# First attention: row 2's exponentials added by DMAs, one key sum a group, and maxima turned to rows on TensorE

### Which function is being tuned?

```python
q = jnp.einsum('bqd,hd->bqh', x, wq).reshape(B, Qlen, 32, 32)
k = jnp.einsum('bkd,hd->bkh', ctx, wk).reshape(B, Klen, 8, 32)
v = jnp.einsum('bkd,hd->bkh', ctx, wv).reshape(B, Klen, 8, 32)
k = jnp.repeat(k, 4, axis=1)      # 4 query heads use one key head
v = jnp.repeat(v, 4, axis=1)
scores = jnp.einsum('bhqd,bhkd->bhqk', q, k) / np.sqrt(32)
attn = jax.nn.softmax(scores, axis=-1)
out = jnp.einsum('bhqk,bhkd->bhqd', attn, v)
```

### What was edited?

- POOL adds rows 0 and 1 into `esum`. When row 2's exponentials are there, a DMA issued by POOL adds them to `esum`, one DMA of 128x1024 f32 for each head, with the DMA's own addition (`accum_op`). Then POOL adds row 3. PE multiplies `esum` with ones once a group, at tile 5 of the next group. The last group does as before. The rooms of rows 2 and 3 are free when the fold of row 2 and the addition of row 3 are done.
- The maxima (128x16) are transposed on PE into PSUM at tile 11 of the group before (the first ones among the query projections), DVE splits the 16x128 result into high and low part, and two DMAs put them into the two rows of the queries; DRAM is not used. To suit that, the maximum tiles take queries in contiguous runs of 128, where they took every fourth query.
- 46 maximum tiles, not 44, run ahead among the query projections, and the others are two places earlier.

```diff
-NE0 = 44
+NE0 = 46
...
+        nmr = [gh_more[0:R0 * TT, i * P:(i + 1) * P] for i in range(2)]
+        NM_BANK0 = 3
+        nm_bank = lambda g: NM_BANK0 if g == 0 else RB0
...
-            places = [2 * i + 12, 2 * i + 13]
+            places = [2 * i + NE0 - NI0, 2 * i + NE0 - NI0 + 1]
+        TURN0, TURN_AT = 5, 11
...
             def pack_max(g):
                 wait(nm_lo, g + 1)
-                sp.dma_start(max0s[g].rearrange("k (n t) -> n k t", t=TT), nmp[:, :, :].bitcast(F32)).then_inc(m_stored, 16)
-                wait(m_stored, (g + 1) * 16)
-                sp.dma_start(qp[NK0:NK0 + 2, g % 3, :, :].rearrange("r j n -> r (j n)").bitcast(F32),
-                             max0s[g].rearrange("(r j) n -> r (j n)", r=2)).then_inc(m_packed[g % 2], 16)
+                for r in range(2):
+                    sp.dma_start(qp[NK0 + r:NK0 + r + 1, g % 3, :, :].rearrange("r j (t n) -> r (j t) n", n=P).bitcast(F32),
+                                 nmr[r].bitcast(F32)).then_inc(m_packed[g % 2], 16)
...
-                pe.matmul(ps[:, item_bank(g, k), :], qp[0:NK0, g % 3, j, :].rearrange("p (n t) -> p t n", t=TT)[:, t, :],
+                pe.matmul(ps[:, item_bank(g, k), :], qp[0:NK0, g % 3, j, t * P:(t + 1) * P],
                           kp[0:NK0, g % 3, half * 512:(half + 1) * 512], start=True, stop=True).then_inc(s0_ready, 1)
...
+            def turn_max0(g):
+                if g == 0:
+                    wait_acc(A_Q0 + 1 + NM_BANK0)
+                pe.wait_ge(nm_found, g + 1)
+                pe.transpose(ps[0:R0 * TT, nm_bank(g), 0:P], nm0[:, :], ident[:, :]).then_inc(nm_turned, 1)
...
-            def pair_sums(g, p):
-                pe.wait_ge(pair_added, R0 * (pair0(g, p) + 1))
+            def key_sums(g):
+                pe.wait_ge(nm_lo, min(g + 2, KV0))
+                if g < KV0 - 1:
+                    pe.wait_ge(rows_added, R0 * (g + 1))
+                else:
+                    pe.wait_ge(pair_added, R0 * KV0)
...
-            PAIR_AT, LATE_AT = 13, 5
+            SUMS_AT, LAST_AT = 5, 13
...
+                    if i == TURN_AT and g + 1 < KV0:
+                        if g > 0:
+                            pe.wait_ge(row0_out, g)
+                        turn_max0(g + 1)
...
-                    if g < KV0 - 1 and i == PAIR_AT:
-                        pair_sums(g, 0)
-                    if g > 0 and i == LATE_AT:
-                        pair_sums(g - 1, 1)
-                    if g == KV0 - 1 and i == PAIR_AT:
-                        pair_sums(g, 0)
+                    if g > 0 and i == SUMS_AT:
+                        key_sums(g - 1)
+                    if g == KV0 - 1 and i == LAST_AT:
+                        key_sums(g)
...
                     sc.wait_ge(pv0_done, row + 1)
-                    if not direct0(*divmod(row, UT)):
-                        sc.wait_ge(pair_added, R0 * pair0(row // UT, row % UT // 2) + head + 1)
+                    before_g, u0 = divmod(row, UT)
+                    if u0 < 2:
+                        sc.wait_ge(pair_added, R0 * before_g + head + 1)
+                    elif u0 == 2 and before_g < KV0 - 1:
+                        sc.wait_ge(folded[head], 16 * (before_g + 1))
+                    elif before_g < KV0 - 1:
+                        sc.wait_ge(rows_added, R0 * before_g + head + 1)
...
-            def add_pair(g, p):
-                if pair0(g, p) > 0:
-                    po.wait_ge(pair_used, pair0(g, p))
+            def fold(g, j):
+                po.wait_ge(pair_added, R0 * g + j + 1)
+                po.wait_ge(exp0_done, chunk0(g, j, 2, 1) + 4)
+                po.dma_start(out=esum[:, j, :], in_=room0(g, j, 2), accum_op=ALU.add).then_inc(folded[j], 16)
+
+            def add_rows(g):
+                if g > 0:
+                    po.wait_ge(sums_used, g)
                     po.sem_inc(pool_steps, 1)
                 for j in range(R0):
-                    po.wait_ge(exp0_done, chunk0(g, j, 2 * p + 1, 1) + 4)
-                    po.tensor_tensor(esum[:, j, :], room0(g, j, 2 * p), room0(g, j, 2 * p + 1), ALU.add).then_inc(pair_added, 1)
+                    po.wait_ge(exp0_done, chunk0(g, j, 1, 1) + 4)
+                    po.tensor_tensor(esum[:, j, :], room0(g, j, 0), room0(g, j, 1), ALU.add).then_inc(pair_added, 1)
+                    if j > 0:
+                        fold(g, j - 1)
+                fold(g, R0 - 1)
+                for j in range(R0):
+                    po.wait_ge(folded[j], 16 * (g + 1))
+                    po.wait_ge(exp0_done, chunk0(g, j, 3, 1) + 4)
+                    po.tensor_tensor(esum[:, j, :], esum[:, j, :], room0(g, j, 3), ALU.add).then_inc(rows_added, 1)
...
-                high = nmp[:, 0:R0, :].rearrange("p j t -> p (j t)")
-                v.tensor_reduce(high, halves, X, ALU.max, negate=True).then_inc(nm_hi, 1)
                 v.tensor_reduce(nm0[:, :], halves, X, ALU.max, negate=True).then_inc(nm_found, 1)
+            def split_max0(g):
+                rows = ps[0:R0 * TT, nm_bank(g), 0:P]
+                if g > 0:
+                    v.wait_ge(m_packed[(g - 1) % 2], ((g - 1) // 2 + 1) * 32)
+                v.wait_ge(nm_turned, g + 1)
+                v.tensor_copy(nmr[0], rows).then_inc(nm_hi, 1)
                 v.wait_ge(nm_hi, g + 1)
                 v.sem_inc(dve_steps, 1)
-                v.wait_ge(nm_found, g + 1)
-                v.sem_inc(dve_steps, 1)
-                v.tensor_tensor(nmp[:, R0:2 * R0, :].rearrange("p j t -> p (j t)").bitcast(F32), nm0[:, :], high.bitcast(F32),
-                                ALU.subtract).then_inc(nm_lo, 1)
+                v.tensor_tensor(nmr[1], rows, nmr[0].bitcast(F32), ALU.subtract).then_inc(nm_lo, 1)
```

More of the change, by code:

```diff
@@ L208, in block_program @@
         sum0s = nc.dram_tensor("sum0s", [KV0, R0 * T], F32).ap()
-        max0s = nc.dram_tensor("max0s", [KV0, 2 * R0, T], F32).ap()
         inv0s = nc.dram_tensor("inv0s", [KV0, R0 * T], F32).ap()
@@ L255, in block_program @@
         nm0 = sb("nm0", [P, R0 * TT], F32)
-        nmp = sb("nmp", [P, 2 * R0, TT], F32R)
+        to_align = sb("to_align", [P, 2 * R0, TT], F32)
         sum0 = sb("sum0", [P, R0 * T // P], F32)
@@ L371, in block_program @@
         v0_copied = sem("v0_copied")
-        m_stored = sem("m_stored")
         m_packed = [sem(f"m_packed{i}") for i in range(2)]
@@ L377, in block_program @@
         mx0_done = sem("mx0_done")
+        nm_turned = sem("nm_turned")
         nm_hi = sem("nm_hi")
@@ L391, in block_program @@
         pair_added = sem("pair_added")
-        pair_used = sem("pair_used")
+        rows_added = sem("rows_added")
+        sums_used = sem("sums_used")
+        folded = [sem(f"folded{j}") for j in range(R0)]
         act0_done = sem("act0_done")
@@ L499, in room0 @@
             return more0[:, n - RX0, :] if n < RM0 else last0[:, :]
-        def pair0(g, p):
-            return 2 * g + p
         def direct0(g, u):
@@ L523, in early0 @@
             k = n - EARLY0
-            return [divmod(k, NI0)] if 0 <= k < NE0 else []
+            more = max(0, n + 3 - (KV0 - 2) * DC)
+            ks = [k] if more == 0 else [k + more - 1, k + more]
+            return [divmod(m, NI0) for m in ks if 0 <= m < NE0]
         ROUTER, ROUTED, LOW0, GATE0 = 0, 5, 6, 7
@@ L1005, in stream0 @@
                     max_scores0(g, k)
+                    if (g, k) == (1, TURN0):
+                        turn_max0(0)
+            def turn_max0(g):
[3 more added lines that the diff above has]
+                pe.transpose(ps[0:R0 * TT, nm_bank(g), 0:P], nm0[:, :], ident[:, :]).then_inc(nm_turned, 1)
             for g in range(KV0):
@@ L1029, in scores0 @@
                 if j == 0 and u == 0 and i == 0:
-                    pe.wait_ge(m_packed[g % 2], (g // 2 + 1) * 16)
+                    pe.wait_ge(m_packed[g % 2], (g // 2 + 1) * 32)
                 c, n = 2 * u + i, chunk0(g, j, u, i)
@@ L1063, in pv0 @@
                 mm.then_inc(pv0_done, 1)
-            def pair_sums(g, p):
-                pe.wait_ge(pair_added, R0 * (pair0(g, p) + 1))
-                if p == 0:
+            def key_sums(g):
[4 more added lines that the diff above has]
+                    pe.wait_ge(pair_added, R0 * KV0)
+                if g == 0:
                     pe.wait_ge(ones0_laid, 1)
-                    if g > 0:
-                        pe.wait_ge(row0_out, g)
+                else:
+                    pe.wait_ge(row0_out, g)
                 for i in range(2):
@@ L1074, in pair_sums @@
                         mm = pe.matmul(ps[strip(j), RB0, :], ones0[:, :], esum[:, j, i * T:(i + 1) * T],
-                                       start=p == 0 and i == 0, stop=p == 1 and i == 1, skip_group_check=True)
-                mm.then_inc(pair_used, 1)
-            PAIR_AT, LATE_AT = 13, 5
+                                       start=i == 0, stop=g < KV0 - 1 and i == 1, skip_group_check=True)
+                mm.then_inc(sums_used, 1)
+            SUMS_AT, LAST_AT = 5, 13
```

(11 more changed lines are left out.)

### What did one profiled run look like?

One profiled execution on the slowest core, in us unless ns is written; L12 is line 12 of the kernel. 1 busy time (PEld: TensorE's weight loads), 2 busy tenths in 40 slices (PEclk: granted clock), 3 DMA queues, 4 the chain that ended last, 5 costly groups with the idle time before them and its releaser, 6 DMA issues.

```text
span 878.5 us, 11811 instructions; the slowest of 8 cores (875.6 to 878.5 us)
## 1 busy us (share of the span) xinstructions
PE 853.8 (97%) x4382; PEld 644.6 (73%) x4382; DVE 450.7 (51%) x705; ACT 441.1 (50%) x715; POOL 484.2 (55%) x236
## 2 busy tenths in 40 slices
PE   6999999999999999999999999999999999999997
PEld 5898875555555436888788888887788888887775
DVE  2544886777777623771501604035555545556554
ACT  3252265666656674421412114348576775775651
POOL 4644365768676642532544223766275866854484
PEclk9999999999999999999999999999999999999999
DMA  7666232122211004632422125565635545654281
GB/s 184 204 171 176 75 79 56 27 46 68 69 43 30 14 19 141 193 107 62 143 82 85 50 73 166 170 221 130 164 117 179 169 124 161 177 136 114 72 197 56
DMA packets 71978, 99.94 MB, mean 114 GB/s; under 512 B 19904, under 2 KB 35520, under 8 KB 71904
## 3 DMA queue, kind: packets, MB, share of 16 engines
q1 hardware_dynamic: 71920, 99.18, 40.0%
HBM read 85.24 MB, written 7.62 MB: 106 GB/s over the span
## 4 chain that ended last, share of the span: by engine, by line
PE 86%; POOL 3%; DMA 3%; ACT 2%; issue 2%; DVE 2%; SPq 1%; ACTq 0%; DVEq 0%; POOLq 0%
PE ps L894 19%; PE ps L896 18%; PE ps L895 18%; PE ps L1000 8%; PE ps L1035 7%; PE ps L1056 6%; PE ps L1024 3%; PE ps L1074 3%; ACT e L1599 1%; PE ps L958 1%; DMA x<-in_x_in_dram 1%; POOL esum L1728 1%; DMA graw<-in_aw_dram 1%; DMA craw<-in_ctxT_dram 1%; POOL gl L1683 1%
## 5 line engine op out<-in xcount | busy, mean ns | idle before, releaser
L1683 POOL TENSOR_TENSOR gl<-graw,gh 128x1024 fp32r<-128x1024 f32 (+1 forms) x69 | 140.1, 2034 | 211.2 <-ACT gh L1405 211.1
L1894 DVE TENSOR_REDUCE half<-ps 128x1 f32<-128x512 f32 x256 | 161.1, 683 | 55.7 <-PE ps L1000 55.1
L1405 ACT ACTIVATE gh<-graw 128x1024 fp32r<-128x1024 f32 (+1 forms) x69 | 62.8, 910 | 180.0 <-PE ps L896 168.3
L1498 ACT ACTIVATE ex<-ps 128x512 f32<-128x512 f32 x176 | 92.3, 608 | 49.8 <-PE ps L1035 48.8
L1000 PE MATMUL ps<-kp,qp 96*128 96x512 f32 x256 | 109.6, 428 | 0.1
L1035 PE MATMUL ps<-qp,kp 98*128 98x512 f32 x256 | 102.8, 420 | 0.6 <-ACT ex L1498 0.6
L1815 DVE TENSOR_TENSOR pl<-ps,ph 128x512 fp32r<-128x512 f32 x96 | 65.3, 685 | 64.0 <-ACT ph L1405 64.0
L1000 PEld LDWEIGHTS ps<-kp,qp 96*128 96x128 f32 x256 | 79.2, 310 | 18.0 <-DVE half L1894 6.1
L1405 ACT ACTIVATE ph<-ps 128x512 fp32r<-128x512 f32 x96 | 56.8, 597 | 66.2 <-PE ps L1024 53.6
L2030 DVE TENSOR_REDUCE nmax<-ps 128x1 f32<-128x1536 f32 x32 | 56.2, 1758 | 52.9 <-PE ps L896 52.9
L1035 PEld LDWEIGHTS ps<-qp,kp 98*128 98x128 f32 x256 | 48.7, 193 | 42.1 <-issue 21.8
(11 more groups left out here) (306 smaller groups left out, 2048.9 us busy)
## 6 DMA issues: line engine op xcount, KB each, us to landing
graw<-in_wo_dram SPq DMA_DIRECT2D x24, 512.0 KB, 4.6
graw<-in_wq_dram SPq DMA_DIRECT2D x22, 512.0 KB, 4.4
craw<-in_ctxT_dram SPq DMA_DIRECT2D x15, 512.0 KB, 4.7
graw<-in_w_kv_dram SPq DMA_DIRECT2D x24, 256.0 KB, 2.9
x<-in_wq_dram SPq DMA_DIRECT2D x9, 512.0 KB, 4.1
graw_more<-in_wq_dram SPq DMA_DIRECT2D x9, 512.0 KB, 5.2
qp<-qh SPq DMA_DIRECT2D x64, 64.0 KB, 2.0
graw<-in_wbase_dram SPq DMA_DIRECT2D x8, 512.0 KB, 3.5
```

The lines of the kernel that those rows point to most:

```text
L1405: return sc.activation(o, i, ACT.Copy, scale=scale)
L1498: sc.activation(room0(g, j, u)[:, i * T:(i + 1) * T], ps[:, st_bank(c), :], ACT.Exp).then_inc(exp0_done, 1)
L1683: return po.tensor_tensor(o, i, h.bitcast(F32), ALU.subtract)
L1894: v.tensor_reduce(half0[:, g % 2, j, t, half:half + 1], ps[:, item_bank(g, k), :], X, ALU.max).then_inc(mx0_done, 1)
```

### How long did it take before?

| | |
|---|---|
| Time, median of 3 runs | 882.8 us (882.28 to 942.77) |
| Profiled execution: its time, its span | 880.32 us, 878.5 us |
| Spans of the 8 cores | 875.6 to 878.5 us |
| Granted TensorE clock, by core | 0.996 to 1.0 of full speed |
| PE busy | 853.8 us (97%) |
| POOL busy | 484.2 us (55%) |
| DVE busy | 450.7 us (51%) |
| ACT busy | 441.1 us (50%) |
| DMA queue | 99.18 MB, 40.0% of 16 engines |
| First to last key sum on PE (L1074) | 136.6 to 328.5 us |

### What did the forecast say?

PE was taken to bound the stage: 12 us saved by seven key sums, less 2 for transposes and 1 for DVE, leaves 9, or 7 with POOL's loop. Forecast 876 us, range 869 to 895.

### Did it help?

The edit saved 0.5% of the run time.

| | before | after |
|---|---|---|
| Time, median | 882.7 us (29 runs) | 877.9 us (29 runs) |
| Ratio after / before | | 0.995, 95% interval 0.9936 to 0.9964 |
| Profiled execution: its time, its span | 880.32, 878.5 us | 878.86, 877.1 us |
| Spans of the 8 cores | 875.6 to 878.5 us | 866.6 to 877.1 us |

A forecast was written before the change was run, and what follows sets the result against it.

The forecast's parts named there:

- A key sum costs 1.6 to 1.8 us of PE: PE in the steady groups: one key sum costs 1.6 to 1.8 us; removing seven of fifteen saves 12 us.
- Eight transposes cost 2 us: PE: eight transposes of the maxima, with their weight loads, add back an estimated 2 us.
- DVE may hold up the maximum tiles: DVE, with more work per shorter group, may delay the maximum tiles a little, an estimated 1 us.
- The way through DRAM was off the path: Maxima's old route through DRAM: not on the critical path, so removing it gains nothing.
- POOL, the folds and the key sum form a loop: Refilling `esum` each group: about 21.5 us plus four DMA issues; 24.3 us at 0.7 us each, 25.5 at 1 us.
- the way to the slower side: Issues of 2 us or half-rate, queued adding DMAs: loop 29.5 us, kernel about 907 us; slower by over 2%: chance 0.13.
- Folds that land within 9 us cost little: Folding DMAs of 512 KB: the last has about 7 us before its sum; landing in up to 9 us costs little.
- POOL's pace takes 2 us: POOL's loop over the groups: 9 us gained if POOL keeps up, 7 us in all taken as likeliest.

### Why was the prediction right, and where its terms were wrong?

The forecast was 876 us, with 869 to 895 as range; 877.9 us was measured. The total is close because errors cancelled. **The main cause of the outcome:** seven key sums fewer on PE, the engine that bounds the stage, are worth 11.8 us. With the new way of the maxima alone the stage, from the first score to the last copy of key sums, took 221.1 us, and with the whole change 209.3 us on the six cores that stay at full clock, when the key sum of group 6 stands four tiles later and waits for nothing. About 4.5 us of this are given back within the stage. In the last group (from one copy of key sums to the next, around the end of group 6) PE reaches the key sum of group 6 up to 3.7 us before POOL has added row 3, and all cores then or shortly before run for a few microseconds at the lower of the two clocks, 1.2 GHz and not 2.4. The stage as changed took 213.8 us, 7.8 us less than the 221.6 us before. The mean core of the profile saved 5.9 us, as its first score came 0.7 us later and the rest of the program took 1.2 us longer. With the maxima's way alone the rest took 1.1 us longer too, and in a second trace of the changed kernel 0.5 us, so the folds are not behind it. The time is the slowest core's.

- *A key sum costs 1.6 to 1.8 us of PE; seven go, 12 us.* Right: a steady group took 28.3 us with the maxima's way alone and 26.6 us with the folds too, and the stage lost 11.8 us with the key sum of group 6 four tiles later, 1.69 each.
- *Eight transposes cost 2 us, and DVE may hold up the maximum tiles, 1 us.* A transpose does push the next matmul back by 0.20 us, 1.6 us in all. But the new way of the maxima as a whole cost nothing: with it alone a group took 28.3 us, not 28.4, and the kernel 882.3 us beside 882.27. The score and maximum matmuls of a group took 16.8 us of PE and not 17.1; why was not tried. The seven sums come out whole, so DVE took nothing either.
- *The way through DRAM was off the path.* Right: with the maxima's way alone, and so without DRAM, the kernel took 882.3 us beside 882.27. In the last group of the kernel before, PE did wait 0.33 us on core 3 for the maxima to come back from DRAM, but then waited less for POOL at the next key sum, 0.53 us where it is 0.94 on core 0; PE's idle time around these two points was 1.5 us on every core.
- *POOL, the folds and the key sum form a loop; an issue of 1 us makes it 25.5 us, against a group of 26 us, and half the gain goes.* The mechanism is there and its size nearly right: from the start of a key sum to POOL's last addition for the next it took 25.8 us. What it was held against was wrong: 26 us was only the width of the stretches that were read; the group was 28.4 us long, and 26.6 us after. POOL was ready 0.8 us before the key sum in most steady groups, 0.1 us at the least. There the loop therefore took none of the gain. The same slip made the way to the slower side, a loop of 29.5 us and a kernel of 907 us, too dear. The Trainium skill, page "DMA: Bandwidth & Descriptors", section "SWDGE vs HWDGE vs iDMA", has accumulating DMAs issued from GpSimd alone, which writes their descriptors in software; the trace agrees, with a software_dynamic queue of 14.68 MB and POOL's issues of 0.9 to 1.5 us, four a group.
- *Folds that land within 9 us cost little.* Right: 25 of the 28 landed in 5.1 to 5.4 us at the median, the other three in 7.6 us. In one group POOL stood up to 0.7 us for the last of them on four of the eight cores, and the group was no longer for it.
- *The missing step: the last group.* The forecast counted the last group in, but not as one in which PE has less to do. The maximum tiles run out there, so it took 24.6 us before; POOL's chain for group 6, four additions, four issues and four more additions, doesn't shrink with it. On core 3 PE had 22.2 us of work from one key sum to the next, and the loop took 25.7 us. After the change the last group took 25.8 to 27.8 us. Putting group 6 back to two key sums brought 24.7 us and took the half clock away on all eight cores, even with one key sum more for PE to do; moving the key sum by four tiles took the wait away and left half clock on two cores.
- *POOL's pace takes 2 us, spread over all groups.* It took nothing in the steady ones; what was lost, about 4.5 us, was lost in the last. That the forecast came within 2 us of the time is luck: it took off 3 us for the transposes and DVE, which cost nothing together, and 2 us for a wait that cost more and stood elsewhere.
- Why the time fell by 4.8 us and the mean core by more: the spans now lie further apart. On the chip of the experiments the kernel before had a mean core of 878.3 us and a slowest core of 880.9 us on average, the changed kernel 871.0 and 874.5 us; in the 29 runs of the changed kernel it was 871.6 and 876.3 us. Half clock costs each core a different amount, 1.7 or 3.4 us in the stage and 0 to 5.1 us from 800 us on in the profile, and in that profile the slowest core is the one with most of it, 8.5 us on core 3; in a second trace it was not, so it is not the whole of the spread. Why the changed kernel shows a ratio of 0.9924 beside the experiments and 0.995 in the 29 runs stays open; the intervals overlap.

The Trainium skill, page "TensorE: Matmul & The Clock Gate", section "What's actually happening", says that a gate passes a part of the clock's pulses by how busy PE has been. This case agrees, with 3.4 us lost in the 20 us in which PE waited 3.66 us on core 3, and none lost where group 6 had two key sums and a wait of 0.98 us. What stays open is how thin the work may be: after the last maximum tile PE did two score matmuls for every tile that ACT could take, some cores fell to half clock there with no wait ahead (two of eight in one trace of the changed kernel, one in the other, two with the key sum of group 6 four tiles later), others didn't, and with the key sum that used to stand at tile 13 of group 6 all of them stayed up. That it was this sum's work and not its side effects on POOL was not tried by itself.

### What carries over to other kernels?

Where work moves from the bounding engine to one with room, look at the first and last round by themselves: the bounding engine's round there may be shorter, and the helper's is not. Here the place of one key sum was worth 4.4 us of stage time. Work that is taken out of a thin stretch can cost clock as well as time, so place what remains where the stretch is thinnest. And take the length of a round from two equal events in the timeline, not from the window that one happens to read.

### What did the runs show of the hardware?

- An adding DMA within SBUF of 128x1024 f32 landed in 5.1 to 5.4 us at the median (7.6 us for three of the 28), somewhat slower than plain loads of that size (3.7 to 4.9 us in the same profile), with 9.0% of the DMA engines' time for 28 of them.
- Taking every fourth query as weights took 310 ns a load; taking them in a row took 188 ns. The matmuls went from 428 to 425 ns, and a group with all of the maxima's new way was 0.1 us shorter; what the loads alone are worth was not tried.
- POOL's additions in place, `esum` with a room, took 10.1 us for four, where those of two rooms took 9.4 us for four; whether the operands or the folds in flight are the cause was not tried.
